# A Toeplitz table stored by lags, and gates that leave as 24 rows

### What is the reference?

```python
mod = (silu(c) @ wmod).reshape(B, 6, 1, C)
sa, ca, ga, sb, cb, gb = (mod[:, i] for i in range(6))
ga = (2 * (ga >= 0) - 1) * maximum(abs(ga), 0.25)       # gb likewise
h = layernorm(x) * (1 + ca) + sa
x = x + ga * attn(h)
h = layernorm(x) * (1 + cb) + sb
x = x + gb * tanh(h @ w0 @ w1 @ w2 + bias)

def attn(x):                                            # B 4, T 2048, C 256, N 64, H 1024
    h = layernorm(x, norm1_w, norm1_b)
    E = exp(-(softplus(log_tau) * softplus(log_dt))[:, None] * arange(T))
    K = mix @ E                                         # one kernel of taps per channel
    x = x + causal_convolution(h, K) + D * h
    g = layernorm(x, norm2_w, norm2_b)
    return x + gelu(g @ fc1_w.T + fc1_b) @ fc2_w.T + fc2_b
```

### Which lines change?

The Toeplitz table is stored in eight pieces of eight lags from all 128 partitions of each half of the channels, where it was eight pieces of 16 channels, all 64 lags. The gates' columns are transposed on TensorE to 24 rows and leave in one transfer; VectorE works them out behind pair 3 of the Toeplitz stage, from a copy of the modulation columns that it takes out of PSUM in the first sweep. The partial sum of the softplus' series stands in PSUM, and the first tap's sum reads PSUM directly. The shifts of two steps (`rest_of`) move ahead of work of the setup.

```diff
+    LAG_PIECES = 8
+    LAGS = HALF // LAG_PIECES
...
+        gate_r = w_raw[0:len(GATES) * KB * B, WEIGHT_BANKS % RAW_RING, 0:P]
...
+        series = ps[:, SIDE_BANK, 3 * P:3 * P + 2]
...
             def store_gates():
-                sp.wait_ge(gates_set, 1)
-                    for q in GATES:
-                        for k in range(KB):
-                            dst = bass.AP(tensor=gate_d.tensor, offset=q * C + k * P, ap=[[1, P], [len(GATES) * C, B]])
-                            sp.dma_start(dst, gate_c[:, q, k, :]).then_inc(gates_out, 16)
+                sp.wait_ge(gate_rows, 1)
+                dst = bass.AP(tensor=gate_d.tensor, offset=0, ap=[[P, len(GATES) * KB], [len(GATES) * C, B], [1, P]])
+                sp.dma_start(dst, gate_r).then_inc(gates_out, 16)
...
-            def store_toep(slot):
+            def store_toep(piece):
+                lags = slice(piece * LAGS, (piece + 1) * LAGS)
                 for k in range(KB):
-                    chans = slice(slot * SLOT_CHANS, (slot + 1) * SLOT_CHANS)
-                    row = kpad[chans, k, :]
-                    src = bass.AP(tensor=row.tensor, offset=row.offset + HALF - 1, ap=[row.ap[0], [-1, HALF], [1, HALF]])
-                    dst = toep_d[:, k * P + chans.start:k * P + chans.stop, :].rearrange("s c t -> c s t")
+                    row = kpad[:, k, :]
+                    src = bass.AP(tensor=row.tensor, offset=row.offset + HALF - 1 - lags.start, ap=[row.ap[0], [-1, LAGS], [1, HALF]])
+                    dst = toep_d[lags, k * P:(k + 1) * P, :].rearrange("s c t -> c s t")
                     sp.dma_start(dst, src).then_inc(k_out, 16)
...
             for k in range(G):
-                if k == 3:
-                    store_gates()
...
+                if pair == GATE_PAIR + 1:
+                    store_gates()
...
+            act.wait_ge(gate_tr, 1)
+            act.copy(gate_r, tr[0:len(GATES) * KB * B, WEIGHT_BANKS % 2, 0:P]).then_inc(gate_rows, 1)
...
-            absx, y, den, s, s2, q, pos = (spl[:, i, :] for i in range(7))
+            absx, y, den, s, s2, total, pos = (spl[:, i, :] for i in range(7))
+            q = series
...
             for j in range(LOG1P_TERMS - 1, 0, -1):
                 chain(v.scalar_tensor_tensor(q, q, 1.0 / (2 * j + 1), s2, ALU.add, ALU.mult))
+            rest_of(-1, 1)
             chain(v.scalar_tensor_tensor(q, q, 1.0, s, ALU.add, ALU.mult))
             chain(v.tensor_scalar(pos, logs[:, :], 0.0, None, ALU.max))
-            chain(v.scalar_tensor_tensor(q, q, 2.0, pos, ALU.mult, ALU.add))
-            chain(v.scalar_tensor_tensor(nega[:, 0:1], q[:, 0:1], -1.0, q[:, 1:2], ALU.mult, ALU.mult))
-            rest_of(-1, 1)
+            chain(v.scalar_tensor_tensor(total, q, 2.0, pos, ALU.mult, ALU.add))
+            chain(v.scalar_tensor_tensor(nega[:, 0:1], total[:, 0:1], -1.0, total[:, 1:2], ALU.mult, ALU.mult))
...
+            rest_of(0, 0)
             v.wait_ge(wz_tr, 1)
             v.tensor_copy(w_z[:, :], side[:, P:2 * P]).then_inc(wz_done, 1)
...
-            v.tensor_tensor(kpad[:, :, HALF - 1], kpad[:, :, HALF - 1], dcol[:, 0, :], ALU.add).then_inc(k_ready, 1)
-            rest_of(0, 0)
+            v.tensor_tensor(kpad[:, :, HALF - 1], side[:, 2 * P:3 * P].rearrange("p (k d) -> p k d", k=KB)[:, :, 0], dcol[:, 0, :], ALU.add) \
+                .then_inc(k_ready, 1)
             step(1, 1)
-            gate_columns()
+            v.wait_ge(columns_mm, 1)
+            v.tensor_copy(mod_c[:, :, :, :], mod_columns).then_inc(columns_out, 1)
...
+                if pair == 3:
+                    gate_columns()
...
+                if pair == GATE_PAIR:
+                    pe.wait_ge(gates_set, 1)
+                    pe.wait_ge(wt_lo, WEIGHT_BANKS - 1)
+                    pe.transpose(tr[0:len(GATES) * KB * B, WEIGHT_BANKS % 2, 0:P], gate_c[:, :, :, :].rearrange("p q k b -> p (q k b)"),
+                                 ident[:, :]).then_inc(gate_tr, 1)
```

More of the change, by code:

```diff
@@ L60, in adaln_block @@
     SLOT_PAIRS = SLOT_CHANS // BANK_CHANS
+    FC1_BANKS = KB * HID // BANK
+    WEIGHT_BANKS = FC1_BANKS + MB * C // BANK
     HALF_STEP = G * B * CH + 8
     BETWEEN = 7104
+    LAG_PIECES = 8
+    LAGS = HALF // LAG_PIECES
     assert N == HALF and B * C == 2 * BANK and KB == 2 and G % 4 == 0 and 2 * HALF == P
@@ L87, in adaln_block @@
         size_c = tile(ctx, "size_c", [P, 2, KB, B])
+        mod_c = tile(ctx, "mod_c", [P, 4, KB, B])
         mhalf = tile(ctx, "mhalf", [P, 2, B])
@@ L206, in adaln_block @@
         columns_mm, gate_step, gates_set = sem("columns_mm"), sem("gate_step"), sem("gates_set")
+        columns_out = sem("columns_out")
+        gate_tr, gate_rows = sem("gate_tr"), sem("gate_rows")
         decay_done, mix_tr, mix_step, wz_tr, wz_done, dg_done = (sem("decay_done"), sem("mix_tr"), sem("mix_step"),
@@ L348, in adaln_block @@
         N_SP = LOG1P_TERMS + 9
-        FC1_BANKS = KB * HID // BANK
-        WEIGHT_BANKS = FC1_BANKS + MB * C // BANK
-        assert WEIGHT_BANKS + 2 <= PAIRS
+        GATE_PAIR = WEIGHT_BANKS + 1
+        assert GATE_PAIR + 1 < SLOT_PAIRS * (TOEP_SLOTS - 2)
         def weight_bank_at(pair):
@@ L410, in store_gates @@
             def store_gates():
-                sp.wait_ge(gates_set, 1)
-                with nc.allow_non_contiguous_dma(reason="a few hundred words, once"):
-                    for q in GATES:
-                        for k in range(KB):
-                            dst = bass.AP(tensor=gate_d.tensor, offset=q * C + k * P, ap=[[1, P], [len(GATES) * C, B]])
-                            sp.dma_start(dst, gate_c[:, q, k, :]).then_inc(gates_out, 16)
+                sp.wait_ge(gate_rows, 1)
+                dst = bass.AP(tensor=gate_d.tensor, offset=0, ap=[[P, len(GATES) * KB], [len(GATES) * C, B], [1, P]])
+                sp.dma_start(dst, gate_r).then_inc(gates_out, 16)
             def exchange(k):
@@ L467, in _ @@
                     load_x(k + 6, k % 2)
-                if k < TOEP_SLOTS:
+                if k < LAG_PIECES:
                     store_toep(k)
                 if k == TOEP_FROM:
-                    sp.wait_ge(k_out, 16 * KB * TOEP_SLOTS)
+                    sp.wait_ge(k_out, 16 * KB * LAG_PIECES)
                     sp.wait_ge(side_done, SIDE_JOBS)
@@ L487, in _ @@
                     load_toep(pair // SLOT_PAIRS + SLOTS)
+                if pair == GATE_PAIR + 1:
+                    store_gates()
                 if pair in GATE_AT:
                     sp.wait_ge(conv_mm, 2 * pair + 2)
-                    sp.wait_ge(gates_out, 16 * KB * len(GATES))
+                    sp.wait_ge(gates_out, 16)
                     rows(*GATE_AT[pair], gates_in)
@@ L930, in gate_columns @@
             def gate_columns():
-                v.wait_ge(columns_mm, 1)
-                ga_c, sb_ps, cb_ps, gb_c = (mod_columns[:, q, :, :] for q in range(4))
+                v.wait_ge(columns_out, 1)
+                ga_c, sb_ps, cb_ps, gb_c = (mod_c[:, q, :, :] for q in range(4))
                 sign, size = size_c[:, 0, :, :], size_c[:, 1, :, :]
@@ L1126, in mm @@
                 return pe.matmul(o, lhs, rhs, start=start, stop=stop)
+            pe.wait_ge(ident_set, 1)
             pe.wait_ge(sil_step, 3)
-            pe.wait_ge(ident_set, 1)
             for k in range(KB):
@@ L1204, in y_of @@
                 else:
-                    pe.wait_ge(gates_set, 1)
+                    pe.wait_ge(columns_out, 1)
                 for b in range(B):
```

### Where does the old version spend its time?

The page is one execution under the profiler, slowest core; times in us unless marked ns, Lnnn a source line. Parts: engine busy times, 40 slices in busy tenths (PEclk is TensorE's granted clock), DMA queues, the critical chain, the costliest instruction groups (busy, mean ns, idle before and its releaser), DMA issues.

```text
span 664.4 us, 11803 instructions
## 1 busy us (share of the span) xinstructions
PE 580.5 (87%) x4377; PEld 515.4 (78%) x4377; DVE 517.0 (78%) x763; ACT 339.2 (51%) x629; POOL 304.4 (46%) x189
## 2 busy tenths in 40 slices
PE   5568168477996999999999999999999999999974
PEld 2546155356894989899899998999989999899973
DVE  6789376588765687888878888788897888888864
ACT  3469276685113434636546355463463644636433
POOL 5679465688784232432424325333253242432432
PEclk8589786899997999999999999999999999999996
DMA  6577977878634000202202012021020210202201
GB/s 205 160 165 122 66 179 150 186 179 196 171 84 127 1 1 1 65 1 64 63 0 63 12 51 63 0 63 33 30 63 0 63 55 8 63 0 65 64 1 63
DMA packets 61704, 48.95 MB, mean 74 GB/s; under 512 B 25445, under 2 KB 56298, under 8 KB 61674
## 3 DMA queue, kind: packets, MB, share of 16 engines
q1 hardware_dynamic: 61362, 48.53, 30.1%
q10 hardware_dynamic: 312, 0.01, 0.0%
HBM read 27.54 MB, written 12.60 MB: 60 GB/s over the span
## 4 chain that ended last, share of the span: by engine, by line
PE 72%; issue 8%; POOL 8%; DVE 8%; ACT 3%; DMA 0%; SPq 0%; POOLq 0%; ACTq 0%; DVEq 0%
PE ps L1126 39%; PE ps L1294 28%; PE ps L1270 4%; POOL z L542 4%; POOL h L558 3%; DVE ps L804 1%; DVE spl L911 1%; PE ps L1231 1%; POOL rstd L552 1%; ACT z L643 1%; DVE ym L849 1%; ACT fT L737 0%; DVE hid_lo L999 0%; DVE bn L804 0%; DVE s L1060 0%
## 5 line engine op out<-in xcount | busy, mean ns | idle before, releaser
L732 ACT ACTIVATE gel<-ps,fc1b_c 128x512 f32<-128x512 f32 x128 | 87.6, 685 | 192.0 <-PE ps L1126 145.6
L1294 PE MATMUL ps<-fc_hi,hid_hi 128*128 128x256 f32 x512 | 146.0, 285 | 0.2 <-DVE hid_lo L999 0.2
L1294 PE MATMUL ps<-fc_hi,hid_lo 128*128 128x256 f32 x512 | 144.9, 283 | 0.0
L1294 PE MATMUL ps<-fc_lo,hid_hi 128*128 128x256 f32 x512 | 144.4, 282 | 0.0
L592 POOL TENSOR_TENSOR xr<-s,xr 128x1024 f32<-128x1024 f32 (+1 forms) x17 | 38.7, 2276 | 184.6 <-DVE s L1062 184.6
L999 DVE TENSOR_TENSOR hid_lo<-gel,hid_hi 128x512 fp32r<-128x512 f32 x128 | 114.1, 891 | 4.4
L1126 PE MATMUL ps<-g_hi,fc_hi 128*128 128x512 f32 x256 | 103.0, 402 | 2.3 <-DVE g_lo L999 2.3
L1126 PE MATMUL ps<-g_lo,fc_hi 128*128 128x512 f32 x256 | 101.5, 397 | 0.0
L1126 PE MATMUL ps<-g_hi,fc_lo 128*128 128x512 f32 x256 | 101.4, 396 | 0.0
L1294 PEld LDWEIGHTS ps<-fc_hi,hid_hi 128*128 128x128 f32 x512 | 96.6, 189 | 4.1 <-DVE hid_lo L999 0.6
L1294 PEld LDWEIGHTS ps<-fc_lo,hid_hi 128*128 128x128 f32 x512 | 96.6, 189 | 3.4
(11 more groups left out here) (144 smaller groups left out, 1184.4 us busy)
## 6 DMA issues: line engine op xcount, KB each, us to landing
h<-in_L_attn_x_dram SPq DMA_DIRECT2D x16, 512.0 KB, 5.0
zh<-zr SPq DMA_DIRECT2D x64, 128.0 KB, 3.2
xr<-in_L_attn_x_dram SPq DMA_DIRECT2D x16, 512.0 KB, 4.6
out_dram<-tb SPq DMA_DIRECT2D x15, 512.0 KB, 3.2
toep_d<-kpad SPq DMA_DIRECT2D x16, 256.0 KB, 8.3
toep<-toep_d SPq DMA_DIRECT2D x16, 256.0 KB, 4.0
w_raw<-in_L_attn_fc_w_dram SPq DMA_DIRECT2D x8, 256.0 KB, 4.3
wm<-in_L_wmod_dram SPq DMA_DIRECT2D x1, 1024.0 KB, 11.7
```

Of the source, the lines that this page charges most:

```text
L732: act.activation(gel[:, m % 2, :], f1[:, m % 2, :], ACT.Gelu, bias=fc1b_c[:, m:m + 1]).then_inc(gelu_done, 1)
L1294: last = pe.matmul(by_batch(acc)[:, b, :], g[:, ring, b * P:(b + 1) * P], w[:, m, :], start=m == 0 and n == 0 and b % 2 == 0, stop=m == MB ...
```

### How long did it take before?

| what | value |
|---|---|
| median of 3 runs | 668.59 us (667.89 to 669.79) |
| the profiled execution, its own time | 666.1 us |
| its span | 664.4 us |
| busy, share of the span: TensorE, VectorE, ScalarE, GpSimd | 87%, 78%, 51%, 46% |
| `toep_d<-kpad`, 16 transfers of 256 KB | 8.3 us to landing (median) |
| `zh<-zr`, 64 transfers of 128 KB | 3.2 us to landing (median) |
| `gate_d<-gate_c`, 6 transfers of 2 KB | 12.8 us to landing (median) |

### What did the forecast say?

The first sweep was taken as bound by VectorE and GpSimd, about 7 us a group, and SyncE's queue. Savings of 22 + 5.7 + 2 - 3, about 27 us, gave 642 us, range 634 to 653.

### Faster or slower?

Change in run time: -5.2%.

The changed kernel takes 634.21 us (median of 4 runs, 633.48 to 634.92), against 668.91 us before on the same chip (667.89 to 669.79): a ratio of 0.9482, 95% interval 0.9462 to 0.9501, 34.7 us less. The profiled execution has a span of 631.8 us, 32.6 us shorter; the profiled execution of the kernel before took 666.1 us, 2.8 us less than that kernel's median, so the traces hold 32.6 of the 34.7 us.

The account below looks back on a forecast made before the run.

Parts of the forecast that it names:

- The rate of the store: First sweep, Toeplitz store: 74 GB/s from 16 partitions leaves engines idle; from all partitions half the time, 2.5 us less a group.
- the sum: Whole kernel: 22 + 5.7 + 2 - 3, about 27 us saved.
- The rival that was named: Toeplitz store: 74 GB/s belongs to 256-byte DRAM writes, exchanges wait 3 us more; 673 us; chance of slower 0.03.
- The pace of a group: First sweep: VectorE and GpSimd need about 7 us; groups fall from 10 to 7.2 us, eight take 58 us, 22 less.
- The gate transfers: First sweep, SyncE's queue: a 13.45 us stall follows the six gate transfers and goes with them, within the 22 us.
- The gate columns: Leaving VectorE's path in the first sweep saves 5.7 us; returning in the Toeplitz stage costs 2 to 3 us.
- The term of 3 us: Toeplitz stage: the columns' operations return where TensorE sets the pace with little slack, 2 to 3 us back.
- The series in PSUM: Setup's softplus series: eight operations took 5.49 us; PSUM should save some 3 us, entered as 2 in the total.

### Why was the prediction right in its direction and 8 us short?

Predicted were 642 us, 634 to 653, which is 27 us less than before; measured were 634.2 us, 34.7 less, at the very edge of that range.

The main cause of the 34.7 us is the Toeplitz store: it left from 16 neighbouring SBUF partitions, held SyncE's queue for about 6 us a group of 128 tokens, and kept each exchange of normed halves from landing in time. With that store alone put back the changed kernel took 655.1 us instead of 634.2, 20.9 us more. The prediction named this wait behind the store, and the runs bear it out; why the store is slow it had only in part, as the first point says.

- *The rate of the store.* The prediction read 74 GB/s at a DMA share of 0.66 as idle engines due to 16 source partitions, and expected half the time from all partitions, 2.5 us less a group. The direction holds, the size was too small: the packets of a group took about 2.4 us instead of 6, 3.6 us less. This size did not enter the sum, which went by the pace below: without the stall and with 2.5 us less in each of eight groups, 79.7 us would have come to 46.3 and not to the 58 that were predicted. The share did not tell how much faster the store could get. The rival that was named, that the 74 GB/s belong to 256-byte writes to DRAM, falls too: the fast store writes the same 256 bytes a packet. And it is the neighbourhood of the partitions, not their count: 16 partitions 8 apart gave 633.5 us, 16 neighbours writing the same DRAM addresses 655.8 us. The Trainium skill (SBUF — State Buffer, "Door 1: The DMA port swizzle") gives partitions 0 to 15 four of SBUF's 16 ports toward the DMA engines and about 104 GB/s; the trace agrees in kind for most of these stores, with 70 to 82 GB/s for their rows of 256 bytes while one is alone, but not for the one behind the stall in the kernel before, whose packets took 3.0 us at up to 295 GB/s. Worked out from that page's formula, as an estimate, 16 partitions 8 apart reach eight ports; no run here shows ports as such. So that neighbouring partitions made the store slow is shown; by what mechanism stays open.
- *The pace of a group.* This is the term that was furthest off. The prediction set "about 7 us" for VectorE and GpSimd and 7.2 us for a group after the change; measured were 6.47 us, with no wait for an exchange left. Eight groups gained 28.0 us where the sum had 22. The trace before already had a group without a wait, from 92.25 to 98.72 us, and it lasted 6.47 us.
- *The gate transfers.* The prediction charged the whole stall of 13.45 us to the six transfers of 4-byte words. With the columns and these transfers put back beside the fast store, the wait was 6.5 us and the time 646.0 us, 8.5 us above the kernel with the columns alone. The total still held, since the store, to which the rest of that stall falls by difference, went too; that was luck, for as a price for the gates alone it was about double.
- *The gate columns.* Predicted were 5.7 us gained in the first sweep by taking them out of it and 3 us lost in the Toeplitz stage. Put back into the sweep, they delayed it by 6.0 us, and the Toeplitz stage got only 0.8 us shorter; the kernel took 637.5 us, 3.3 us more. The term of 3 us took TensorE to have little slack for VectorE's work; in the trace it waits for VectorE only 0.34 us behind the columns, since VectorE's additions had been waiting for TensorE, 10.6 us in that stage without the columns and 8.8 us with them.
- *The series in PSUM.* Predicted were 2 us. The eight operations did save 3.9 us (1.57 instead of 5.49), but two operations behind them ran into GpSimd and lasted 1.97 and 2.25 us where their like take 0.2, and a shift moved ahead of them waited 1.5 us for GpSimd. So the last operation of the softplus ends at 22.07 us, where it ended at 20.34 before: the part that was to save 2 us ends 1.7 us later. The first exchange is issued at 32.61 us instead of 33.41, 0.8 us earlier, with the moved shifts (`rest_of`) in that figure; what each part of the setup is worth was not tried.

The single costs do not quite add up. At VectorE's last addition in the Toeplitz stage that the second sweep waits for, store, columns and word transfers, each put back, cost 22.4, 5.3 and 7.9 us, 35.6 us in all, where the kernels differ by 32.7 us. In the eight groups they nearly do: there the store alone cost 22.1 us and the word transfers 6.7, and the kernel before, with both, 28.0. Most of the rest lies ahead of these groups, where the columns cost 6.0 us and the store 1.4 singly and the two kernels differ by 5.05; why is not shown.

### What carries over to other kernels?

When a queue's transfers set the pace, look at what one of them moves while it is alone: 75 GB/s, where the same engines move around 300 GB/s for others, is a sign that its shape is wrong, and where its source partitions lie is the first thing to look at. Stores of single words belong in a few rows, made by a transpose, and away from a queue that something waits for. Tiny operations of VectorE on SBUF beside a busy GpSimd are priced by the GpSimd operation that they meet, about 2 us here and not 0.2; moving some of them to PSUM pays on the path only if the next ones do not meet it in turn. And the pace to plan with can be read from a group of the kernel before that did not wait.

### What did the runs show of the hardware that was not expected?

- A store from 16 partitions that are 8 apart is as fast as one from all 128: 4.9 and 4.8 us to landing, 633.5 and 634.2 us in all. From 16 neighbours it took 7.2 to 8.3 us to land (medians of three kernels), in both orders in DRAM that were tried.
- One store from 16 neighbours moved its packets in 3.0 us all the same, at up to 295 GB/s: the one whose packets began 11.0 us behind its issue and not 2.6 us.
- An operation of VectorE on a single word a partition was held for 2.25 us by a GpSimd operation. Eight that read their running sum from PSUM took 1.57 us together, under a GpSimd operation of 2.34 us.
